# The router's input stage moved from a block of its own into the attention block

### Which function is being tuned?

```python
x = x + xattn(layernorm(x), ctx)        # y @ Wp + bp at its end
x_in = layernorm(x)                     # called x2 in the kernel
var = mean(square(x_in), axis=-1)
r_in = x_in * rsqrt(var + 1e-6) * rsqrt(256) * router_scale
logits = r_in @ router_w                # softmax, top 2, combine weights * per_expert_scale
out = einsum('bleh,ehd,ble->bld', gelu(x_in @ gate0) * (x_in @ gate1), linear_w, combine)
x = x + out
```

### Which lines change?

The block of the router inputs is gone. Its work for all four batches is a list of jobs, `ROUTER_TAIL`, that TensorE and VectorE do in the attention block behind the last weighing, through the three PSUM banks of the maxima. VectorE takes over the copies of the transposes from ScalarE, and finds each inverse root itself, from an integer seed and three rounds of Newton, once for each batch and once for the mean squares. The mean square of x2 is worked out from the variance and that root instead of from x2. x and the router's weights are loaded during attention's 14th group, into the place of the last two experts' weights; so the weights of these two experts (four loads, 3 MB) are issued behind the last logits, on the sync engine, at the end of the block. `y_all` is laid out by batch, so that it is transposed without a copy.

```diff
+ROUTER_TAIL = [job for _b in range(B - 1) for job in pair(TURN_Y, _b) + pair(PRODUCT, _b)] + pair(TURN_X2, 0)
+ROUTER_TAIL += [("sums", NG - 1, 1)] + pair(TURN_X2, 1) + [(LOGITS, 0)] + pair(TURN_X2, 2) + [(LOGITS, 1), (LOGITS, 2)]
+ROUTER_TAIL += pair(TURN_Y, 3) + pair(PRODUCT, 3) + pair(TURN_X2, 3) + [(LOGITS, 3)]
...
     if n == NG:
-        return [("sums", NG - 1, 1)]
+        return ROUTER_TAIL
...
-            pieces = [(e, which) for e in range(E) for which in range(2)]
+            pieces = [(e, which) for e in range(E - 2) for which in range(2)]
...
-                load_weights(*pieces.pop(0))
+                if pieces:
+                    load_weights(*pieces.pop(0))
+                if n == NG - 3:
+                    load_router_inputs()
...
-            for piece in pieces:
-                load_weights(*piece)
...
+            for b in range(B):
+                store_rows(out_rows, x1, b, x1_ready)
+                store_rows(x2_rows, x2, b, x2_ready)
+            sp.wait_ge(rows_stored, 16 * 2 * (B + 1))
+            sp.wait_ge(max_done, MAX_AT[LOGITS, B - 1] + 1)
+            for e in range(E - 2, E):
+                for which in range(2):
+                    load_weights(e, which)
...
+            def copy_turned(job):
+                kind, b, c = job
+                dve.wait_ge(max_ready, MAX_AT[job] + 1)
+                dve.tensor_copy(turned[TURNED.index((kind, b)) % 2][:, c, :], max_bank(*job)[:, :]).then_inc(max_done, 1)
...
+            def measure_x1(b):
+                dve.wait_ge(max_done, MAX_AT[PRODUCT, b, 1] + 1)
+                dve.sem_inc(x1_ready, 1)
+                for j in range(QT):
+                    ins = dve.bn_stats(stats[:, j, :], x1[b][:, j, :])
+                link(ins)
+                for j in range(QT):
+                    ins = dve.bn_aggr(mean_var_c[:, b * QT + j, :], stats[:, j, :])
+                link(ins)
+
+            def root_of(out, var, eps):
+
+                n = out.shape[1]
+                r, t, whole = root_c[:, 0, 0:n], root_c[:, 1, 0:n], root_c[:, 2, 0:n].bitcast(I32)
+                link(dve.tensor_scalar(r, var, eps, None, ALU.add))
+                link(dve.tensor_scalar(whole, r.bitcast(I32), 1, None, ALU.logical_shift_right))
+                link(dve.tensor_scalar(out.bitcast(I32), whole, -1.0, ROOT_SEED, ALU.mult, ALU.add))
+                for _ in range(ROOT_ROUNDS):
+                    link(dve.tensor_tensor(t, out, out, ALU.mult))
+                    link(dve.scalar_tensor_tensor(t, t, -0.5, r, ALU.mult, ALU.mult))
+                    link(dve.scalar_tensor_tensor(out, t, 1.5, out, ALU.add, ALU.mult))
...
+            def find_rms():
+
+                var = mean_var_c[:, :, 1]
+                link(dve.tensor_tensor(rms[:, :], rstd_c[:, :], rstd_c[:, :], ALU.mult))
+                link(dve.tensor_tensor(square_mean[:, :], var, rms[:, :], ALU.mult))
+                root_of(rms[:, :], square_mean[:, :], RMS_EPS)
+                link(dve.tensor_scalar(rms[:, :], rms[:, :], float(C) ** -0.5, None, ALU.mult))
...
+            NORM_BEHIND = {(TURN_Y, 1, 1): 0, (TURN_Y, 2, 1): 1, (TURN_X2, 0, 1): 2, (PRODUCT, 3, 1): 3}
...
-        build_router_inputs(nc, a, y_all, x2_rows, out_rows, logits)
```

More of the change, by code:

```diff
@@ L46 @@
 ROOT_STEPS = 6
+ROOT_SEED = float(0x5F3759DF)
+ROOT_ROUNDS = 3
 def root_input(dve, var, eps, root, step, done, scale=1.0):
@@ L230 @@
 TOPK = 2
+NT = B * T // P
+SLOT_TILES = NT * TOPK + E - 1
+DUMP = B * T
 HID = 512
@@ L283, with pair @@
 SUMS_STEP = {1: 3, 0: KS + 3}
+def pair(kind, b):
+    return [(kind, b, 0), (kind, b, 1)]
+TURN_Y, PRODUCT, TURN_X2, LOGITS = "turn_y", "product", "turn_x2", "logits"
+ROUTER_STEP = {}
+ROUTER_TAIL = [job for _b in range(B - 1) for job in pair(TURN_Y, _b) + pair(PRODUCT, _b)] + pair(TURN_X2, 0)
+ROUTER_TAIL += [("sums", NG - 1, 1)] + pair(TURN_X2, 1) + [(LOGITS, 0)] + pair(TURN_X2, 2) + [(LOGITS, 1), (LOGITS, 2)]
+ROUTER_TAIL += pair(TURN_Y, 3) + pair(PRODUCT, 3) + pair(TURN_X2, 3) + [(LOGITS, 3)]
+TURNED = [(TURN_Y, 0), (TURN_Y, 1), (TURN_Y, 2), (TURN_X2, 0), (TURN_X2, 1), (TURN_X2, 2), (TURN_Y, 3), (TURN_X2, 3)]
 def max_jobs(n):
@@ L296, in max_jobs @@
             jobs += [("unit", n + 1, u, c) for u in units_of_step(step) for c in chunks_of(u)]
+        else:
+            jobs += ROUTER_STEP[step] if step in ROUTER_STEP else []
     return jobs
@@ L315, in last_unit, with build_attention @@
     return MAX_AT["unit", n, u, chunks_of(u)[-1]] + 1
-def build_attention(nc, a, scr, y_all, w_gate, w_down, experts_loaded):
+def build_attention(nc, a, scr, y_all, w_gate, w_down, experts_loaded, x2_rows, out_rows, logits):
     with ExitStack() as ctx:
@@ L333, in build_attention @@
         xnT = [carve(w_gate, (B + 2) * QT * C, CH * T).rearrange("p (c t) -> p c t", c=CH)]
-        for g in (12, 8):
-            xnT.append(y_all[:, g:g + 4, :, :].rearrange("p g q f -> p (g q f)").rearrange("p (c t) -> p c t", c=CH))
+        for b in (3, 2):
+            xnT.append(y_all[:, b, :, :].rearrange("p q f -> p (q f)").rearrange("p (c t) -> p c t", c=CH))
         xnT.append(carve(w_gate, half, CH * T).rearrange("p (c t) -> p c t", c=CH))
@@ L365, in build_attention @@
         y_cross = sb("y_cross", [P, QT, GH, D])
+        gone = stacks[(NG - 2) % 2]
+        x1 = [carve(w_gate, (E - 2) * CH * 2 * HID + b * QT * C, QT * C).rearrange("p (j c) -> p j c", j=QT)
+              for b in range(B)]
+        turned = [carve(w_down, (E - 2) * HC * C + i * CH * T, CH * T).rearrange("p (c t) -> p c t", c=CH)
+                  for i in range(2)]
+        assert B * QT * C == 2 * CH * 2 * HID and 2 * CH * T == 2 * HC * C
+        zero_rows = carve(values[(NG - 2) % 2][:, :, :].rearrange("p k f -> p (k f)"), 0, C)
+        spare = gone.values[:, :, :].rearrange("p k f -> p (k f)")
+        wp, bp_row = carve(spare, 0, CH * C).rearrange("p (c n) -> p c n", c=CH), carve(spare, CH * C, C)
+        x2 = [y_all[:, b, :, :] for b in range(B)]
+        wr, wr_scaled = sb("wr", [P, CH, E]), sb("wr_scaled", [P, CH, E])
+        router_scale = sb("router_scale", [P, CH])
+        mean_var_c = sb("mean_var_c", [P, NT, 2])
+        rstd_c, rms = sb("rstd_c", [P, NT]), sb("rms_c", [P, NT])
+        square_mean = sb("square_mean", [P, NT])
+        root_c = sb("root_c", [P, 3, NT])
         ps_max = [ctx.enter_context(nc.psum_tensor(f"ps_max{i}", [P, T], F32)) for i in range(MAX_BANKS)]
@@ L368, in build_attention, with y_of @@
         ps_sum = ctx.enter_context(nc.psum_tensor("ps_sum", [P, T], F32))
+        def y_of(n):
+            g = n % (H // GH)
+            return y_all[:, n // (H // GH), :, g * GH * D:(g + 1) * GH * D]
         def front_bank(item):
@@ L403, in build_attention @@
         inv_ready, y_added = sem("inv_ready"), sem("y_added")
+        x1_loaded = [sem(f"x1_loaded{b}") for b in range(B)]
+        wp_loaded, bp_loaded, wr_loaded = sem("wp_loaded"), sem("bp_loaded"), sem("wr_loaded")
+        x_biased, zero_set, wr_ready = sem("x_biased"), sem("zero_set"), sem("wr_ready")
+        x1_ready, x2_ready, link_step = sem("x1_ready"), sem("x2_ready"), sem("link_step")
+        rows_stored, logits_scaled = sem("rows_stored"), sem("logits_scaled")
         pe_passed, pool_passed, sp_passed = sem("pe_passed_b"), sem("pool_passed_b"), sem("sp_passed_b")
@@ L491, in load_weights, with load_router_inputs @@
                 sp.dma_start(w[:, bass.ds(e * m, m)], a[name][:, bass.ds(e * m, m)]).then_inc(experts_loaded, 16)
-            pieces = [(e, which) for e in range(E) for which in range(2)]
+            def load_router_inputs():
+                for b in range(B):
+                    sp.dma_start(x1[b], a["x"][b].rearrange("(j p) c -> p j c", p=P)).then_inc(x1_loaded[b], 16)
+                sp.dma_start(wr[:, :, :], a["router_w"].rearrange("(c p) e -> p c e", p=P)).then_inc(wr_loaded, 16)
+                sp.dma_start(router_scale[:, :], a["router_scale"]).then_inc(wr_loaded, 16)
+                reached_apart(sp, values_ready, NG - 1, sp_passed)
+                sp.dma_start(wp[:, :, :], a["Wp"].rearrange("(c p) n -> p c n", p=P)).then_inc(wp_loaded, 16)
+                sp.dma_start(bp_row[:, :], a["bp"].rearrange("(o n) -> o n", o=1).to_broadcast([P, C])).then_inc(bp_loaded, 16)
+            pieces = [(e, which) for e in range(E - 2) for which in range(2)]
             for n in range(NG - 2):
@@ L504, in _, with store_rows @@
             assert begun == STAGED
-            for piece in pieces:
-                load_weights(*piece)
+            assert not pieces
+            def store_rows(rows, src, b, ready):
+                reached_apart(sp, ready, b + 1, sp_passed)
+                sp.dma_start(rows[b * T:(b + 1) * T].rearrange("(j p) c -> p j c", p=P), src[b]).then_inc(rows_stored, 16)
+            reached_apart(sp, zero_set, 1, sp_passed)
+            for rows in (x2_rows, out_rows):
+                sp.dma_start(rows[DUMP:DUMP + P], zero_rows[:, :]).then_inc(rows_stored, 16)
```

(134 more changed lines are left out.)

198 lines of the change are left out of this document (removed).

### Where does the old version spend its time?

One profiled execution on the slowest core, in us unless ns is written; L12 is line 12 of the kernel. 1 busy time (PEld: TensorE's weight loads), 2 busy tenths in 40 slices (PEclk: granted clock), 3 DMA queues, 4 the chain that ended last, 5 costly groups with the idle time before them and its releaser, 6 DMA issues. The chain is left out here.

```text
span 998.5 us, 16660 instructions
## 1 busy us (share of the span) xinstructions
PE 903.8 (91%) x5131; PEld 468.2 (47%) x5132; DVE 632.9 (63%) x1258; ACT 477.5 (48%) x1006; POOL 284.4 (28%) x500
## 2 busy tenths in 40 slices
PE   6899989999999999999999999957629999999994
PEld 3455444444444444444444444326625666666662
DVE  4657787888888888878878887308661233233321
ACT  3522176777677677766766676852202111111110
POOL 7001023122321232123122212212133445554542
PEclk9999999999999999999999999978558999999997
DMA  8699844245333543454345324024101222222221
GB/s 294 213 318 285 316 164 77 69 114 118 75 101 83 139 76 80 103 118 78 93 89 126 78 68 115 2 68 149 63 3 35 46 43 42 47 46 44 42 48 16
DMA packets 65012, 101.99 MB, mean 102 GB/s; under 512 B 12048, under 2 KB 39440, under 8 KB 63920
## 3 DMA queue, kind: packets, MB, share of 16 engines
q1 hardware_dynamic: 55184, 90.09, 33.1%
q0 software_dynamic: 9760, 11.05, 6.7%
HBM read 63.72 MB, written 36.83 MB: 101 GB/s over the span
## 5 line engine op out<-in xcount | busy, mean ns | idle before, releaser
L684 DVE TENSOR_REDUCE neg_max<-ps_max 128x1 f32<-128x512 f32 (+3 forms) x768 | 428.4, 617 | 56.9 <-PE ps_max L785 30.6
L634 ACT ACTIVATE probs<-ps_bank 128x512 f32<-128x512 f32 (+3 forms) x768 | 363.4, 554 | 140.4 <-PE ps_bank L892 86.9
L791 PE MATMUL ps_max<-k_cross,q_cross 48*128 48x512 f32 x512 | 205.7, 464 | 12.2 <-DVE neg_max L684 1.1
L909 PE MATMUL ps_sum<-probs,values 128*32 128x512 f32 (+3 forms) x1536 | 187.1, 561 | 0.1
L892 PE MATMUL ps_bank<-q_cross,k_cross 50*128 50x512 f32 x512 | 169.3, 439 | 1.3 <-issue 0.9
L1609 PE MATMUL ps_gate<-w_gate,xT_e 128*128 x312 | 150.0, 604 | 1.1 <-ACT xT_e L1566 1.1
L892 PEld LDWEIGHTS ps_bank<-q_cross,k_cross 50*128 50x128 f32 x512 | 85.6, 188 | 90.3 <-ACT probs L634 68.7
L791 PEld LDWEIGHTS ps_max<-k_cross,q_cross 48*128 48x128 f32 x512 | 87.5, 186 | 77.6 <-DVE neg_max L684 66.6
L1569 ACT ACTIVATE gelu<-ps_gate 128x512 f32<-128x512 f32 x39 | 23.3, 597 | 181.8 <-PE ps_gate L1609 181.8
L1587 DVE TENSOR_SCALAR y_out<-ps_y,slot_weight 128x256 f32<-128x256 f32 x39 | 18.9, 484 | 123.6 <-PE ps_y L1625 123.6
L776 PE MATMUL ps_max<-k_self,q_self 48*128 48x128 f32 (+3 forms) x256 | 82.2, 372 | 6.8 <-DVE neg_max L684 3.3
(11 more groups left out here) (209 smaller groups left out, 948.0 us busy)
## 6 DMA issues: line engine op xcount, KB each, us to landing
k_cross<-scr_kc SPq DMA_DIRECT2D x96, 128.0 KB, 4.6
w_gate<-in_gating_w SPq DMA_DIRECT2D x8, 1024.0 KB, 4.8
q_self<-scr_q SPq DMA_DIRECT2D x96, 64.0 KB, 2.2
k_self<-scr_k SPq DMA_DIRECT2D x96, 64.0 KB, 2.2
q_cross<-scr_qc SPq DMA_DIRECT2D x96, 64.0 KB, 2.2
values_in<-scr_v SPq DMA_DIRECT2D x16, 384.0 KB, 6.4
scr_kc<-w_gate SPq DMA_DIRECT2D x8, 512.0 KB, 6.0
scr_kc<-w_down SPq DMA_DIRECT2D x8, 512.0 KB, 6.5
```

Source lines behind the costliest of these rows:

```text
L634: act.activation(probs[step % PROBS][:, head_at(step, i), off:T], bank("score", n, step * GH + i)[:, off:T], ACT.Exp, scale=SCALE)\
L684: dve.tensor_reduce(neg_max[kind][:, c, at:at + 1], scores, AX.X, ALU.max, negate=True).then_inc(max_done, 1)
L791: pe.matmul(take_max_bank("unit", n, u, c)[:, :], rounded(q_cross[n % 2][rows, h % LH, t * P:(t + 1) * P]), rounded(k_cross[n % 2][rows, h ...
L909: ins = pe.matmul(ps_sum[h * VW:(h + 1) * VW, cols], values[slot][:, step, h * VW:(h + 1) * VW], probs[step % PROBS][:, h, cols], start=fi ...
```

### How fast was the old version?

| what | us |
| --- | --- |
| median of 3 runs (1005.38 to 1007.11) | 1006.38 |
| the profiled execution, its own time | 1000.25 |
| its span in the trace | 998.5 |
| VectorE, 4 tiles of one batch: add product to x (2 instructions) | 1.3 |
| VectorE, the same: statistics and their aggregate | 1.41 + 0.36 |
| VectorE, the same: normalise to x2 | 1.38 |
| TensorE, full clock: 32 matmuls with Wp (two batches) | 7.07 |
| TensorE, full clock: 8 transposes of 128x128 (one batch) | 1.04 |
| TensorE, half clock: 8 transposes of x2 (one batch) | 1.96 |
| sync engine, issue of one load of an expert's weights | 0.43 |

### What did the forecast say?

The prediction took VectorE's chain of about 45 us to bound the router inputs, with TensorE mostly hidden behind it. Routing starting 4 us earlier, less 3 us waiting for the scales, gave 1005.3 us, range 1000.5 to 1010.

### Faster or slower?

New time over old: 1.0139, so slower.

With the change the kernel takes 1022.67 us (median of 4 runs, 1017.36 to 1023.93) against 1006.36 us before (4 runs on the same chip, 1005.38 to 1007.11): the medians differ by 16.3 us. The ratio is 1.0139 with a 95% interval of 1.0100 to 1.0179, which makes 14 us slower (10 to 18). The ratios of this document rest only on runs within 1.5% of their kernel's fastest, so a ratio need not be the quotient of the two medians. The profiled execution took 1023.47 us, with a span of 1021.7 us.

The account below looks back on a forecast made before the run.

Parts of the forecast that it names:

- the barrier and the start on loads: Between attention and the router inputs: six us of barrier and nine of start on loads, both removed by the change.
- VectorE's chain of work: Router inputs behind attention: copies 11 us, products 5.3, statistics 7.5, normalising 5.5, roots 10, mean squares 3.2, rest 2; about 45.
- the overlap: Router inputs behind attention: TensorE's some 30 us hide behind VectorE's chain, except about 6 us where VectorE has nothing else.
- Three places: VectorE's waits in the router inputs: first product, third logits, batch 3 from product to transposes; about 6 us together.
- TensorE's own work: Router inputs behind attention: TensorE needs some 30 us, hidden behind VectorE's chain.
- the way to the slower side: Tail gaps halve TensorE's clock; products and transposes emerge for 3 to 4 us; kernel 1009 us; chance of over 0.2% slower 0.29.
- the barrier waits for the issue of the four loads: End of the attention block: four weight loads issued only then, 1.8 us, delay routing's start to near 710.3 us.
- VectorE waits for the expert scales: In routing: the small scales load stands behind 3 MB on the same queue, lands near 718 us; VectorE waits some 3 us.
- the experts' part: The experts, behind routing: forecast as unchanged.
- 5.5 were to be won: From attention's end to the logits: logits ready near 708.5 us instead of 714.1, 5.5 us earlier.
- 4.8 had been forecast: Behind the logits: 1.8 us for issuing the four weight loads and some 3 us waiting for the expert scales.

### Why was the prediction wrong?

The change put all of the router's input work into one list of jobs behind attention, and moved four weight loads behind it. The forecast was 1005.3 us (1000.5 to 1010) and slightly faster; it became 1022.67 against 1006.36, slower by 14 us (10 to 18) by the ratio.

The main cause of the measured outcome is the order of the job list, in which TensorE does three batches of logits ahead of the transposes and products of the last batch, while VectorE, which needs the last batch to go on, has nothing to do. From 697 to 719 us VectorE was busy 5.8 of 21.9 us. With the same jobs in another order (batch 3 ahead of the logits, the sums of the last attention group earlier) and nothing else changed, the stretch from the last weighing to the logits fell from 66.7 to 55.7 us (56.3 before the change), and the kernel to 1010.55 us, a ratio of 1.0034 to the kernel before with an interval (0.9993 to 1.0076) that takes in no difference. TensorE's clock was a little higher with that order (0.78 against 0.71); this belongs to the gain. The second cause is the place of the weight loads: moved behind the load of the expert scales they added nothing, and the stretch from the logits to the experts fell from 36.25 to 30.9 us.

Point by point:

- The forecast that the barrier and the start on loads (some 15 us) would vanish was right: the first transposes begin at 665.1 us, with the end of the last weighing.
- VectorE's chain of work was forecast at "about 45 us", and that was right: busy 40.3 us in 142 instructions, with short gaps between its linked steps. The copies took 10.6, the products 5.4, the normalising 5.5 as forecast.
- The step that failed is the overlap: that TensorE's work "hides behind" VectorE's chain except for waits of "about 6 us". Summed over the timeline, VectorE's waits of over 0.1 us for TensorE or its results come to 23 us, 16.2 of them from 698 to 719 us. Three places had been named for the 6 us: the waits there came to 3.2 us (first product), 3.2 (third logits) and 7.4 (batch 3 from its product to its transposes), 13.8 in all. Waits of 2.5 us each for the first and the second logits had not been named. One batch of logits takes 1.9 us at full clock and 3.55 at half, one batch's products 3.7 and 6.5; three batches of logits in a row with two transposes between them are 12 us, in which VectorE has three small copies and two large ones. Of the 66.7 us the waits are 23, and the other 43 are the chain with its gaps.
- TensorE's own work, put at "some 30" us, took the full clock for granted. It was busy 44.3 us at a mean clock of 0.71. The fall of the clock was named as the way to the slower side, but priced at 3 to 4 us. With added matmuls in TensorE's gaps and the order of the change, the stretch took 61.35 us, 5.3 less, though the clock fell there too, only later. In the trace after the change the clock was 1.00 up to 680 us, 0.84 from 680 to 685, where TensorE had waited 3.2 us for VectorE, and 0.50 from 695 to 710, from the start of a wait of 3.7 us on. The Trainium skill (TensorE: Matmul & The Clock Gate, HAM oscillation) describes a kernel whose short bursts of matmuls alternate with waits for DMA, and which falls back to the low clock at each wait. The trace agrees in part: here the waits are for VectorE, and not every one was followed by a fall. The products of batch 1 also stood behind a wait, of 3.31 us up to 675.08, and took 3.69 us at a clock of 1.00; those of batch 2, behind the 3.22 us up to 683.24, took 5.38. That the clock would also fall in the logits, with TensorE busy, was not foreseen.
- That the barrier waits for the issue of the four loads was right: forecast 1.8 us, measured 1.9 (2.2 against 0.3 us from logits to routing).
- That VectorE waits for the expert scales, a 4 KB load behind 3 MB on one queue, was right: forecast some 3 us, measured 3.5. They landed 7.8 us after their issue, and 2.5 before the change. The Trainium skill (DMA: Bandwidth & Descriptors, Queues, rings and completion order) has each DMA engine take one queue's descriptors in ring order; the landing times agree: 2.5 us with nothing ahead, 7.8 behind 3 MB, 2.8 with the 3 MB issued behind it.
- That the experts' part is unchanged was right: 253.6 against 253.5 us.

In sum, 10.4 us lost up to the logits where 5.5 were to be won, and 5.4 lost behind them where 4.8 had been forecast. The three losses (10.4, 1.9, 3.5) make 15.8 us; the medians differ by 16.3.

With the jobs in the better order the change still won nothing that can be measured: 55.7 us up to the logits, though the kernel before has a barrier and loads in its 56.3 us, and behind the logits the loads' 5.4 us stay. Before the change ScalarE does the copies and VectorE is busy 31.3 us in the stretch; after it VectorE is busy 40. That this added work is what takes back the barrier's time was argued from these sums, not tested by a run.

### What carries over to other kernels?

Where two engines hand work to each other through in-order lists, adding up the busy time of the busier one is not enough: walk through the list with the length of each job at the clock that will hold, and put the jobs that open a new chain (here the last batch) ahead of those whose results nobody waits for. A load that is needed at once must not be issued behind large ones on the same queue, and a barrier waits for the issues ahead of it: the same four loads cost 5.4 us in front of a 4 KB load and the barrier, and nothing behind them.

### What did the runs show that was not expected?

TensorE's clock fell from full (2.4 GHz) to half (1.2 GHz) while the engine was busy. With added matmuls in the gaps it was at 1.00 and fell near 704.6 us, in a run of logits (matmuls with 8 columns each behind a weight load of 128) that had gone on without a break since 702.1, behind a wait of 1.10 us; in the next 5 us at half speed TensorE was busy 5.00 of 5.00 us. With batch 3 ahead of the logits as well it fell near 686 us, about 1 us into the first logits, behind a wait of 0.89, and rose again during added matmuls (1.00 from 700 us on). What in these stretches let it fall was not tested by itself.

Nor does a wait of one length decide it. With batch 3 ahead of the logits and nothing added, TensorE waited 3.31, 3.32 and 3.31 us for VectorE ahead of the products of batches 1, 2 and 3. Behind the first two waits the clock fell to half within about a microsecond (0.57 from 672 to 673 us, 0.50 from 683 to 684); behind the third it stayed at full speed (1.00 from 690 to 695):

```profile
671.74 5.38 PE L1134 MATMUL ps_max<-values_in,w_down 128*128 128x256 f32 x16 [3.31 <-DVE w_down L858]
...
681.32 5.38 PE L1134 MATMUL ps_max<-values_in,w_down 128*128 128x256 f32 x16 [3.32 <-DVE w_down L858]
...
690.88 3.69 PE L1134 MATMUL ps_max<-values_in,w_down 128*128 128x256 f32 x16 [3.31 <-DVE w_down L858]
```

In attention, with the same instructions, the traced executions of five kernels ended between 650.6 and 671.5 us, and one kernel's times spread over 23 us in 22 runs. The five are the kernel after the change and its four variants. Four of them, among them the kernel after, had a stretch at half clock between 130 and 165 us, where TensorE was at least nine tenths busy, behind 5 us (125 to 130) in which it was busy 3.28; the fifth, which ended attention at 650.6 us, and the traced execution of before had the same 3.28 us and no such stretch. Why it comes in some executions stays open.
